# Centring the keys and values ahead of a gated scan, in a transformer block on eight cores

**Profiler page.** The page is one execution under the profiler, slowest core; times in us unless marked ns, Lnnn a source line. Parts: engine busy times, 40 slices in busy tenths (PEclk is TensorE's granted clock), DMA queues, the critical chain, the costliest instruction groups (busy, mean ns, idle before and its releaser), DMA issues.

```text
span 141.0 us, 2982 instructions; the slowest of 8 cores (139.2 to 141.0 us)
## 1 busy us (share of the span) xinstructions
PE 131.2 (93%) x999; PEld 101.7 (72%) x999; DVE 107.5 (76%) x295; ACT 77.9 (55%) x172; POOL 42.7 (30%) x83
## 2 busy tenths in 40 slices
PE   6789999999999988877999999999999999999991
PEld 2168896888966554346488868777999888988880
DVE  0549189989989799988889999957668793437892
ACT  3143847995698829997332535867334314545420
POOL 6405001000030400004103410855746436796000
PEclk9999999999999999999999999999999999999998
DMA  4999999940000000000000000000000000001012
GB/s 98 200 265 267 330 331 339 323 159 2 0 0 5 0 0 0 0 0 5 0 0 2 5 0 0 0 7 0 5 0 2 0 2 5 0 0 42 0 37 74
DMA packets 3678, 8.83 MB, mean 63 GB/s; under 512 B 560, under 2 KB 2224, under 8 KB 3664
## 3 DMA queue, kind: packets, MB, share of 16 engines
q1 hardware_dynamic: 3376, 8.41, 19.8%
q10 hardware_dynamic: 288, 0.23, 0.6%
HBM read 8.12 MB, written 0.52 MB: 61 GB/s over the span
## 4 chain that ended last, share of the span: by engine, by line
PE 81%; DVE 8%; issue 2%; ACT 2%; DMA 2%; POOL 1%; DVEq 0%; POOLq 0%
PE bank_a L892 13%; PE bank_b L892 13%; PE bank_c L1226 10%; PE bank_a L922 6%; PE bank_d L922 4%; PE bank_b L922 3%; PE bank_d L1226 3%; PE bank_b L1074 3%; PE bank_c L986 3%; PE bank_d L958 3%; PE bank_c L922 2%; PE bank_a L958 2%; DMA x_in<-in_x 2%; DVE mx L1640 2%; PE bank_a L1127 2%
## 5 line engine op out<-in xcount | busy, mean ns | idle before, releaser
L447 POOL TENSOR_TENSOR work<-work 128x256 f16<-128x256 f32 x23 | 16.4, 716 | 23.9 <-ACT work L718 23.4
L1226 PE MATMUL bank_c<-wfd_h,work 128*128 128x256 f16 x84 | 17.7, 273 | 0.0
L718 ACT ACTIVATE work<-work 128x256 f16<-128x256 f32 x27 | 11.1, 413 | 10.8 <-PE bank_d L1226 3.6
L440 POOL TENSOR_TENSOR work<-work 128x256 f32<-128x256 f32 x17 | 12.1, 729 | 6.0 <-ACT work L702 5.9
L1734 DVE SCALAR_TENSOR_TENSOR work<-work,bank_b 128x256 f32<-128x256 f32 x14 | 5.8, 414 | 6.8 <-ACT work L711 6.8
L892 PE MATMUL bank_b<-work,wfg_h 128*128 128x256 f16 x56 | 10.7, 273 | 0.2
L892 PE MATMUL bank_a<-work,wfu_h 128*128 128x256 f16 x56 | 10.7, 273 | 0.0
L892 PE MATMUL bank_a<-work,wfg_h 128*128 128x256 f16 x56 | 10.7, 272 | 0.0
L892 PE MATMUL bank_b<-work,wfu_h 128*128 128x256 f16 x56 | 10.5, 273 | 0.0
L711 ACT ACTIVATE work<-bank_a 128x256 f32<-128x256 f32 x14 | 5.3, 382 | 8.4 <-PE bank_a L892 8.4
L1435 DVE SCALAR_TENSOR_TENSOR work<-work,table 128x252 f32<-128x252 f32 (+2 forms) x12 | 5.5, 472 | 5.3 <-ACT work L569 3.5
(11 more groups left out here) (217 smaller groups left out, 370.8 us busy)
## 6 DMA issues: line engine op xcount, KB each, us to landing
stage<-in_wfg SPq DMA_DIRECT2D x2, 896.0 KB, 13.5
stage<-in_wfu SPq DMA_DIRECT2D x2, 896.0 KB, 15.4
stage<-in_wfd SPq DMA_DIRECT2D x2, 896.0 KB, 15.1
wqkv<-in_wqkv SPq DMA_DIRECT2D x2, 256.0 KB, 6.0
out_y<-x SPq DMA_DIRECT2D x4, 128.0 KB, 1.8
x_in<-in_x SPq DMA_DIRECT2D x3, 128.0 KB, 6.6
wgate<-in_wgate SPq DMA_DIRECT2D x1, 272.0 KB, 7.7
wqkv<-in_wqkv SPq DMA_DIRECT2D x2, 128.0 KB, 4.0
```

The costliest lines, as they stand in the source:

```text
L440: pool.tensor_tensor(ff_w[k % 2][i], src, wx[i], ALU.mult).then_inc(weighted.sem, 1)
L447: pool.tensor_tensor(hid_l[k % 2][i], hidden(i, k), hid_h[k % 2][i], ALU.subtract).then_inc(hid_low.sem, 1)
L718: act.activation(hid_h[k % 2][i], hidden(i, k), ACT.Copy).then_inc(hid_high.sem, 1)
L1226: ins = pe.matmul(down_columns(i, t), h[k % 2][i][:, tile(t)], w[:, k, :], start=first and (t == 0 or i == BLOCKS - 1), stop=last, skip_gr ...
```

**Timings so far.**

| what | before |
|---|---|
| time, median of 3 runs | 142.75 us |
| the profiled execution: time | 142.74 us |
| its span, on the slowest core | 141.0 us (all cores 139.2 to 141.0) |
| PE busy | 131.2 us (93%) |
| DVE busy | 107.5 us (76%) |
| ACT busy | 77.9 us (55%) |
| POOL busy | 42.7 us (30%) |
| PE's share of the chain that ended last | 81% |

**Task.**

```python
# attention part, on layernorm(x): 64 sequences of 64 tokens, 16 heads of 16
x_conv = _causal_depthwise_conv(x, conv_w, conv_b)          # 4 taps, then silu
q = _l2norm((x @ Wq.T).reshape(Bq, Tq, N_HEADS, HEAD_DIM))
k = _l2norm((x @ Wk.T).reshape(Bq, Tq, N_HEADS, HEAD_DIM))
v = (x @ Wv.T).reshape(Bq, Tq, N_HEADS, HEAD_DIM)
input_gate = jax.nn.sigmoid(x_conv @ Wig.T + b_ig).reshape(Bq, Tq, N_HEADS, HEAD_DIM)
gamma = jax.nn.sigmoid(x_conv @ Wg.T + b_g).reshape(Bq, Tq, N_HEADS, 1)
bterm = input_gate * k * v
aterm = jnp.broadcast_to(gamma, bterm.shape)                # one decay for a whole head
_, mem = jax.lax.associative_scan(scan_op, (aterm, bterm), axis=1)  # mem[t] = a[t] mem[t-1] + b[t]
mem_n = _group_norm(mem, mn_w, mn_b, N_HEADS, EPS_GN)       # subtracts the mean of each head
out = _group_norm(mem_n * q, gn_w, gn_b, N_HEADS, EPS_GN)
out = out * jax.nn.sigmoid(x_conv @ Wog.T + b_og) @ Wo.T
...
x = x + attn(layernorm(x))
x = x + cross_attention(layernorm(x), ctx)                  # 32 query heads, 8 key heads, width 8
x = x + experts(layernorm(x))                               # 8 routed experts, top 2, and a shared one
```

**Patch.** The centring matrix is applied to the gated product of keys and values ahead of the scan, where it was applied to the scan's result; the decay and the key norm are the same for the channels of a head. ACT copies the centred product back to SBUF, and the squares and the scaling of the memory read the scan's own result. Scan input, scan, squares, scaling and centring of the output are made in two halves of 256 columns. Each projection is two calls, one for each half of the input channels, and other work can stand between them. The sums of the squared queries get a call of their own in another bank. The layernorms' variance scaling goes from POOL to DVE. The nine idle products at PE's head go, POOL makes the identity matrix that PE's first transposes need, and the lists of all engines are dealt anew. The other 18 idle products stay in number, at other places.

```diff
-            def rstd(i, t, stat, done, ln, scale):
-
-                pool.wait_ge(*stat[t].at(i, 2))
+            def rstd(i, t, stat, done, ln):
+
+                pool.wait_ge(*stat[t].at(i, 3))
                 if i == 0 and stat is ln1_stat:
                     pool.wait_ge(filled, FILLS)
-                pool.tensor_scalar(ln[2][i][:, t, :], ln[1][i][:, t, 1:2], 1.0 / scale ** 2, EPS / scale ** 2, ALU.mult, ALU.add).then_inc(done[t].sem, 1)
-                pool.wait_ge(*done[t].at(i, 1))
                 pool.tensor_tensor(ln[2][i][:, t, :], ln[2][i][:, t, :], power[:, :], ALU.pow).then_inc(done[t].sem, 1)
...
             pool.memset(idle[:, :], 0.0).then_inc(filled, 1)
+            pool.wait_ge(filled, 1)
+            pool.affine_select(ident, idle[:, 0:P], [[-1, P]], ALU.not_equal, 1.0, 0, 1).then_inc(ident_ready, 1)
...
-            def mem_squares(i):
+            def keep_keys(i):
                 act.wait_ge(*ctr_ps.at(i, 1))
-                act.activation(both(msq[i]), bank_c[i][:, :], ACT.Square).then_inc(mem_square.sem, 1)
-
-            def keep_mem(i, c):
-
-                act.wait_ge(*ctr_ps.at(i, 1))
-                act.activation(memw[i][:, c, :], bank_c[i][:, c * TOK:(c + 1) * TOK], ACT.Copy,
-                               scale=mn_w[:, c:c + 1]).then_inc(mem_kept.sem, 1)
-
-            def out_squares(i):
-                act.wait_ge(*zctr_ps.at(i, 1))
-                act.activation(both(osq[i]), bank_c[i][:, :], ACT.Square).then_inc(out_square.sem, 1)
+                act.activation(both(kvt[i]), bank_c[i][:, :], ACT.Copy, scale=KEY_SCALE).then_inc(keys_kept.sem, 1)
+
+            def mem_squares(i, c):
+                act.wait_ge(*mem_ready.at(i, c + 1))
+                act.activation(msq[i][:, c, :], memt[i][:, c, :], ACT.Square).then_inc(mem_square.sem, 1)
+
+            def out_squares(i, c):
+                act.wait_ge(*zctr_ps.at(i, c + 1))
+                act.activation(osq[i][:, c, :], centered_columns(i, c), ACT.Square).then_inc(out_square.sem, 1)
...
+            def across(out, w, x, i, k, ready, done, loaded=()):
+
+                pe.wait_ge(*ready.at(i, k + 1))
+                for n in loaded[k:k + 1]:
+                    pe.wait_ge(early_loaded[n], 16)
+                for c in range(KC):
+                    ins = pe.matmul(out[:, c * TOK:(c + 1) * TOK], w[:, k, tile(c)], x[i][:, k, :], start=k == 0 and c == 0,
+                                    stop=k == KC - 1, skip_group_check=True)
+                if k == KC - 1:
+                    ins.then_inc(done.sem, 1)
...
+            def sum_keys(i):
                 pe.wait_ge(*k_square.at(i, 1))
                 pe.wait_ge(*q_square.at(i, 1))
                 pe.wait_ge(*q_kept.at(i, 1))
-                head_sums(bank_a[i][:, 0:TT * HEADS], ksq[i])
-                head_sums(bank_a[i][:, TT * HEADS:2 * TT * HEADS], qsq[i]).then_inc(kq_sums.sem, 1)
+                pe.wait_ge(consts_ready, 1)
+                head_sums(bank_a[i][:, 0:TT * HEADS], ksq[i]).then_inc(k_sums.sem, 1)
+
+            def sum_queries(i):
+
+                pe.wait_ge(*keys_kept.at(i, 1))
+                pe.wait_ge(*q_square.at(i, 1))
+                head_sums(bank_c[i][:, 0:TT * HEADS], qsq[i]).then_inc(q_sums.sem, 1)
...
-            def center_mem(i):
-                pe.wait_ge(*mem_ready.at(i, 1))
+            def center_keys(i):
+                pe.wait_ge(*gated_kv.at(i, 1))
                 for c in range(KC):
-                    ins = centered(bank_c[i], memt[i], c)
+                    ins = pe.matmul(bank_c[i][:, c * TOK:(c + 1) * TOK], center, kvt[i][:, c, :], start=True, stop=True,
+                                    skip_group_check=True)
                 ins.then_inc(ctr_ps.sem, 1)
...
-            keep_clock(9)
-            turn_x(0)
-            project_v(0)
-            project_q(0)
-            project_k(0)
-            turn_x(1)
-            project_ig(0)
-            sum_keys_queries(0)
-            project_gamma(0)
+
+            turn_x(0, 0)
+            turn_x(0, 1)
+            project_v(0, 0)
+            project_v(0, 1)
+            project_q(0, 0)
+            project_q(0, 1)
+            project_ig(0, 0)
+            project_k(0, 0)
+            turn_x(1, 0)
+            turn_x(1, 1)
+            project_k(0, 1)
+            project_ig(0, 1)
+            sum_keys(0)
+            project_q(1, 0)
+            project_gamma(0, 0)
+            project_gamma(0, 1)
+            center_keys(0)
...
+            def norm_eps(i, t, ln, stat, scale):
+
+                dve.wait_ge(*stat[t].at(i, 2))
+                dve.tensor_scalar(ln[2][i][:, t, :], ln[1][i][:, t, 1:2], 1.0 / scale ** 2, EPS / scale ** 2, ALU.mult,
+                                  ALU.add).then_inc(stat[t].sem, 1)
...
-            def scan_input(i):
+            def scan_input(i, c):
 
                 dve.wait_ge(*rk_ps.at(i, 1))
-                dve.wait_ge(*gated_kv.at(i, 1))
-                dve.scalar_tensor_tensor(both(kvt[i]), both(kvt[i]), KEY_SCALE, bank_a[i][:, :], ALU.mult,
-                                         ALU.mult).then_inc(b_ready.sem, 1)
-
-            def scan(i):
-                dve.wait_ge(*b_ready.at(i, 1))
+                dve.wait_ge(*keys_kept.at(i, 1))
+                dve.tensor_tensor(kvt[i][:, c, :], kvt[i][:, c, :], bank_a[i][:, c * TOK:(c + 1) * TOK],
+                                  ALU.mult).then_inc(b_ready.sem, 1)
+
+            def scan(i, c):
+                dve.wait_ge(*b_ready.at(i, c + 1))
                 dve.wait_ge(*decay_ready.at(i, 1))
-                dve.tensor_tensor_scan(both(memt[i]), at[i][:, :, :, :].rearrange("p c b s -> p (c b s)"), both(kvt[i]), 0.0, ALU.mult,
-                                       ALU.add).then_inc(mem_ready.sem, 1)
+                dve.tensor_tensor_scan(memt[i][:, c, :], at[i][:, c, :, :].rearrange("p b s -> p (b s)"), kvt[i][:, c, :], 0.0,
+                                       ALU.mult, ALU.add).then_inc(mem_ready.sem, 1)
...
-            def scale_mem(i):
+            def scale_mem(i, c):
 
                 dve.wait_ge(*rm_ps.at(i, 1))
-                dve.wait_ge(*mem_kept.at(i, KC))
-                dve.scalar_tensor_tensor(both(zt[i]), both(memw[i]), ROOT_SCALE, bank_d[i][:, :], ALU.mult,
-                                         ALU.mult).then_inc(mem_scaled.sem, 1)
+                dve.wait_ge(weights_scaled, 1)
+                dve.scalar_tensor_tensor(zt[i][:, c, :], memt[i][:, c, :], mn_scale[:, c:c + 1], bank_d[i][:, c * TOK:(c + 1) * TOK],
+                                         ALU.mult, ALU.mult).then_inc(mem_scaled.sem, 1)
...
             key_root(1, 4)
-            key_root(1, 5)
-            weight_low(4)
             out_root(0, 0)
             out_root(0, 1)
+            out_root(0, 2)
...
-            mem_root(1, 6)
+            scale_mem(1, 0)
+            scale_mem(1, 1)
             maxima(0, 6)
+            mem_queries(1, 0)
             maxima(0, 7)
+            weight_low(4)
             weight_low(5)
             weight_low(6)
             mask_keys(1)
             weight_low(7)
```

More of the change, by code:

```diff
@@ L180, in build @@
         msq, osq = (shaped(part(0, 512), by_chunk, c=KC) for _ in range(2))
-        memw, outw = (shaped(part(512, 512), by_chunk, c=KC) for _ in range(2))
+        outw = shaped(part(512, 512), by_chunk, c=KC)
         memt, og = (shaped(part(1024, 512), by_chunk, c=KC) for _ in range(2))
@@ L224, in build @@
         y_stored = plain("y_stored")
-        ln1_stat, ln1_rstd = ([signal(f"ln1_{m}{t}", 2) for t in range(TT)] for m in ("stat", "rstd"))
+        ln1_stat, ln1_rstd = ([signal(f"ln1_{m}{t}", per) for t in range(TT)] for m, per in (("stat", 3), ("rstd", 1)))
         xn_ready = signal("xn_ready", TT)
@@ L252, in build @@
         kt_ps, kt_kept, k_masked, k_again = signal("kt_ps"), signal("kt_kept"), signal("k_masked"), signal("k_again")
-        ln2_stat, ln2_rstd = ([signal(f"ln2_{m}{t}", 2) for t in range(TT)] for m in ("stat", "rstd"))
+        ln2_stat, ln2_rstd = ([signal(f"ln2_{m}{t}", per) for t in range(TT)] for m, per in (("stat", 3), ("rstd", 1)))
         xq_ready = signal("xq_ready", TT)
@@ L260, in build @@
         att_ps, att_norm, x2_ready = signal("att_ps", TT), signal("att_norm", 3 * TT), signal("x2_ready", TT)
-        ln3_stat, ln3_rstd = ([signal(f"ln3_{m}{t}", 2) for t in range(TT)] for m in ("stat", "rstd"))
+        ln3_stat, ln3_rstd = ([signal(f"ln3_{m}{t}", per) for t in range(TT)] for m, per in (("stat", 3), ("rstd", 1)))
         hn_ready = signal("hn_ready", TT)
@@ L742, in _ @@
             input_gate(0, 1)
+            conv_activation(1, 0)
+            weight_high(0)
             decay_gate(0, 0)
             decay_gate(0, 1)
-            weight_high(0)
+            keep_keys(0)
             weight_high(1)
+            keys_transposed(0)
             weight_high(2)
[L748 to L751, removed]
+            mem_squares(0, 0)
+            conv_activation(1, 1)
+            mem_squares(0, 1)
```

(227 more changed lines are left out.)

482 lines of the change are left out of this document (233 added, 249 removed).

**Forecast.** The prediction took PE to bound most of the span, with DVE nearly as tight between 50 and 70 us. It summed 142.75 + 0.5 - 0.4 - 1.3 - 0.7 - 1.0 + 1.0 to about 140.9 us, range 138.4 to 143.2.

**Effect.** Slower: a run takes 2.0% more time than it did.

| what | before | after |
|---|---|---|
| time, median | 142.67 us (142.06 to 142.75, 3 runs) | 145.52 us (144.48 to 145.94, 4 runs) |
| ratio after to before | | 1.0201, 95% interval 1.0122 to 1.0281 |
| the profiled execution: time | 142.74 us | 145.85 us |
| its span, on the slowest core | 141.0 us | 144.0 us (all cores 140.6 to 144.0) |
| PE busy | 131.2 us | 129.1 us |

What follows compares the result with a forecast made beforehand.

Steps and rivals of the forecast that it cites:

- fewer gaps between 50 and 70 us: Between 50 and 70 us PE idles 3.3 us; the new order was to win back 1.0 us of it.
- POOL's shorter queue: Two scaling steps leave POOL's queue, a row of 0.20 us and the waits around it: about 0.4 us gained.
- The head's idle products: Nine idle products removed at PE's head, from 1.31 to 5.33 us: 0.5 us lost, as the clock may rise later.
- the centring off the path: Centring of 0.97 us leaves the path to the memory's roots; with halved squares, 1.3 us gained in block 0, 0.7 in block 1.
- The way named as the strongest to a slower kernel: DVE binds through 40 to 70 us, cross attention 2 us later, clock rise 1 us: 145.7 us; slower by over 2%, chance 0.09.
- less 1.0 for DVE: DVE gets the variance scaling and halved operations in a stage where it is full: about 1.0 us lost.

**Why the prediction was wrong.**

The forecast was 140.9 us, with 138.4 to 143.2 for its range; the kernel took 145.52.

**The main cause: the new order of PE's list let its clock fall in the middle.** Between 46.5 and 53.5 us, on the slowest core, PE was busy 4.96 of 7 us, against 6.05 before, with waits of 0.43, 1.06 and 0.48 us; then the granted clock was at half for nearly 7 us on five of the eight cores of the profiled execution, and on ten of the 32 over all four. A core that lost it needed 129.6 to 129.9 us for its stretch behind the query projection, one that kept it 127.2 or 127.3. The kernel before had falls too, of 3.4 us and on five of its eight cores, three of them behind the head; none lasted 7 us. With nine idle products in those waits, and nothing else altered, the clock stayed at 1.00 on every core and the time fell from 145.52 to 144.14 us. The Trainium skill, in "TensorE: Matmul & The Clock Gate", Part 1, says that the chip's watch over PE's activity runs freely and does not start with the kernel; the traces agree, as the same program, with the same gaps (PE busy 4.67 to 5.04 of the 7 us on the three cores, 4.85 to 4.96 on the five), lost its clock on five cores and kept it on three.

**The first step that failed: fewer gaps between 50 and 70 us, counted as 1.0 us gained.** The forecast took it that an order dealt for gaps closes them, and read only idle time. PE's idle time between 50 and 60 us did not change on the slowest core (1.61 us against 1.63, at the lower clock), and on the three that kept their clock it was 1.4 to 2.3 us; it moved next to gaps from 47 us on, and there the price was the clock. What had kept the stretch dense was real work: all eight products of block 1's output gate in one wait, and the centring of block 1's memory at 45 us, which the change makes at 40. Putting the whole projection back between the row scores gave nothing (145.76 us), as a wait of 1.04 us opened ahead of the turned queries, and the clock fell to 0.50 behind it on three of eight cores. In the changed list the projection's two halves fill two waits, and moving it closes one and opens the other.

**A cost left out: the late tile of x.** The change also issues the table of constants ahead of the second tile of x on ScalarE's queue, and no term of the sum had it. The tile landed at 5.75 us, and the mean start of the value projection was 8.38 us, against 7.66. With the tile first alone the kernel took 144.54 us, 0.98 less; on top of the filled gaps it was worth the same (144.14 to 143.12). The forecast's 0.4 us from POOL's shorter queue did not arrive: with the tile first the mean start was 7.72 us, no sooner than before.

**The head's idle products: direction and size about right.** Their loss was put at 0.5 us. With the gaps filled and x early, having them back took the time from 143.12 to 142.56 us, so 0.6. The reason given, that on the slowest core they had not brought the full clock in time, was half of it: on three of eight cores before they had.

**The second step that failed: the centring off the path, counted as 1.3 us for block 0 and 0.7 for block 1; neither shows in the time.** For block 0 the part behind the scan shrank as forecast and more: from the scan to the memory's roots it was 3.44 us, against 5.19. The forecast put the part ahead of the scan at nothing, since "the key roots run anyway" there, and that part grew: from the key sums to the finished key roots it was 4.16 us, against 1.44, as DVE's new list has other work between them, a low part of weights of 1.22 us the longest. The centring, at 22.5 us on the slowest core, and its copy to SBUF were done before the key roots were. So block 0's roots came 10.2 us behind the key sums, against 8.8, where the forecast had them 1.3 us sooner. Block 1's came 0.7 us sooner, as forecast, counted from the same sums, but the cores that kept their clock took no less from the query projection to the end: 127.2 or 127.3 us, against 126.5 to 127.5 on the five cores of the kernel before without a fall behind the head. With the gaps filled, the tile first and the head's idle products back, and the centring, the halves and DVE's added steps kept, the kernel took 142.56 us, and the kernel before 142.52 in the same series. What the centring, the halves, DVE's steps and DVE's new order are each worth was not tried separately, and where block 1's gain goes stays open.

**The way named as the strongest to a slower kernel, 145.7 us, had the right size and the wrong cause.** It was DVE's load pushing the cross attention back by 2 us, and a late clock at the head, so that the number comes so near is luck. Idle products on PE, which take nothing from DVE, gave back half of the loss, and the tile's order a third.

From the kernel with all three repaired to the changed one the steps are 142.56 + 0.6 (head's idle products) + 1.0 (late tile) + 1.4 (clock in the middle) = 145.5. Each is the difference of two medians in one chain of kernels, so they add up by their making; what is measured is the size of each, that the tile's is the same when it is moved alone, and that the chain starts at the time of before. Of the 4.6 us between forecast and result, the late tile and the clock are 2.4; most of the rest is the 2.4 us of net gain (POOL 0.4, centring 2.0, gaps 1.0, less 1.0 for DVE) that never reached the slowest core.

**What to carry to other kernels.**

When a list is dealt anew, compare PE's busy share between old and new order in short stretches, with the granted clock beside it, not the total idle time; real products that move out of a waiting stretch were its filler. Look at all cores for it: with the same gaps some lost their clock and some did not. When an operation moves off a path, time the whole path, from what starts it to what it feeds: here the part behind the scan shrank by 1.75 us and the part ahead of it grew by 3.2. Read the granted clock and span of every core before any theory: on eight cores, a fall that hits some of them sets the time of all. Check the issue order of the very first loads as part of any edit, since the head of this kernel had no slack.

**What the runs showed of the hardware that was not expected.**

The full clock at the head was worth nothing before the change, and much after it. Before, cores whose value projection ran in 2.3 us needed 132.4 to 132.9 us from its start to their end, and the others, at 3.3 us or more, 131.9 to 132.7. The early ones then waited for the second block's norm and for ACT, and at 18.3 us they stood where four of the other five did; later each of the three lost its clock for 3.4 us, from about 19.5 or 54 us. The timeline of such a core of the kernel before:

```profile
7.47 2.31 PE L922 MATMUL bank_d<-work,wqkv 128*128 128x256 f32 x8 [0.47 <-ACT work L569]
...
14.05 0.44 PE L904 MATMUL bank_a<-consts,work 128*128 128x128 f32 x2 [0.58 <-DVE work L1481]
```

In the changed kernel with the gaps in its middle filled, x loaded first and the head's idle products back, the cores whose stretch from the value projection to the product behind the query projection took 4.6 us or less needed only 130.7 to 131.3 us, and those that took 5.0 or more 132.2 to 132.5. With the gaps open, but the idle products at the head, the one early core took 130.7 us as well. So a core whose clock is up early gains 1.5 us or so in the changed kernel, as it keeps the lead and the clock; the slowest core did not have it.

Idle products do not hold a clock by themselves, nor does the wait behind them alone decide. With nine of them at the head and x late, PE then stood idle for 2.10 us on one core, and its granted clock was back at 0.50 for a value projection of 3.78 us; on another the wait was 0.58 us, the projection took 1.99, and the core ended at 138.4 us, against 142.4. But two more cores of the same execution waited 0.59 and 0.61 us and needed 2.95 and 3.78 us for the projection.
